# An attention and frequency-mixing layer on one core: the read of the sums of squares, the last iteration's Newton steps and the last sums take other places in VectorE's order

### What does this kernel compute?

```python
def attn(tokens, norm_w, Wq, Wkv, Wout, q_gamma, k_gamma):     # 16 query heads, 8 key heads, 64 wide
    x = rmsnorm(tokens, norm_w)
    q = (x @ Wq).reshape(b, n, 16, 64).transpose(0, 2, 1, 3)
    k, v = halves of x @ Wkv, as 8 heads
    q = l2norm(q) * (q_gamma + 1) * 8                          # l2norm: x / max(norm(x), 1e-12)
    k = l2norm(k) * (k_gamma + 1) * 8
    q = q.reshape(b, 8, 2, n, 64)
    sim = einsum('bhgid,bhjd->bhgij', q, k)
    sim = tanh(sim / 50) * 50 / 8
    attn = softmax(where(causal, -max, sim))
    return einsum('bhgij,bhjd->bhgid', attn, v) -> [b, n, 1024] @ Wout

def ffn(x, w_real, w_imag, bias):                              # 128 x 128 complex weights
    y_freq = einsum('bnd,do->bno', fft(x), w_real + 1j * w_imag)
    return real(ifft(y_freq)) + bias

x = tokens                                                     # 8 x 512 x 128
x = x + layernorm(attn(layernorm(x), ...))
x = x + layernorm(ffn(layernorm(x), ...))
```

### What was edited?

`inverse_norms` is split: the read of the bank into `ssg` becomes `floor_squares`. In iterations that prepare a next batch it is called at the ends of slots 1 and 3 right behind the slot's first sums; in slot 1 that is ahead of the output mix and its statistics (`mix_out`, `y_stats`). In the last iteration the remaining steps of `inverse_norms(7, 1)` move from the start of slot 0 to behind the normalization of pair 1. Behind the last iteration, the sums of the last unit go between the two weighings of the pair before, the last mix goes behind the last inversion, and the second residual of batch 6 goes behind the statistics of the last output projection. The orders of the other engines and of the DMA queue are as before.

```diff
+            def floor_squares(m, group):
+                use = ("ssq", m, group)
+                wait(ve, *written(*use))
+                ve.tensor_scalar(ssg[:], bank_of(*use)[:, 0:P], NORM_FLOOR, None, ALU.max).then_inc(copied(*use)[0], 1)
+
             def inverse_norms(m, group):
...
-                use = ("ssq", m, group)
-                wait(ve, *written(*use))
-                ve.tensor_scalar(ssg[:], bank_of(*use)[:, 0:P], NORM_FLOOR, None, ALU.max).then_inc(copied(*use)[0], 1)
-                wait(ve, *copied(*use))
+                wait(ve, *copied("ssq", m, group))
                 wait(ve, rn_stored, 16 * chain)
                 then(ve.tensor_scalar(ssh[:], ssg[:], -0.5, None, ALU.mult))
...
-            def weigh(b, i):
+            def weigh(b, i, groups=range(G)):
...
-                for g in range(G):
+                for g in groups:
                     wait(ve, av_done, G * n + g + 1)
                     wait(ve, *((last_spread, g + 1) if last else (spread_done[g], 32 * (n + 1))))
                     ve.tensor_tensor(og[g][:], acc[:, g, :], spread[:, g, :], ALU.mult).then_inc(og_done, 1)
+                if G - 1 not in groups:
+                    return
...
             def iteration(b, par, post, late, prep, ahead):
                 p, nb = b - 1, b + 1
                 for i in range(PAIRS):
-                    if i == 0:
+                    if i == 0 and prep:
                         inverse_norms(b, 1)
...
+                    if i == 0 and not prep:
+                        inverse_norms(b, 1)
                     sums(b, G * i)
+                    if prep and i % 2 == 1:
+                        floor_squares(nb, i // 2)
...
             token_stats(1)
+            floor_squares(0, 0)
             inverse_norms(0, 0)
             normalize(0, 0)
+            floor_squares(0, 1)
             batches(iteration)
-            weigh(B - 1, PAIRS - 2)
+            weigh(B - 1, PAIRS - 2, (0,))
             sums(B - 1, UN - 1)
+            weigh(B - 1, PAIRS - 2, (1,))
+            invert(B - 1, PAIRS - 1)
             mix_out(B - 2)
-            invert(B - 1, PAIRS - 1)
             y_stats(B - 2)
             weigh(B - 1, PAIRS - 1)
-            second_residual(B - 2)
             for half in range(2):
                 wait(ve, last_op, half + 1)
                 stats_half(1, half, lambda t: score[0][:, half, (t % 2) * P:(t % 2 + 1) * P])
+            second_residual(B - 2)
             for half in range(2):
                 last_residual(half)
```

### What did one profiled run look like?

The page is one execution under the profiler, slowest core; times in us unless marked ns, Lnnn a source line. Parts: engine busy times, 40 slices in busy tenths (PEclk is TensorE's granted clock), DMA queues, the critical chain, the costliest instruction groups (busy, mean ns, idle before and its releaser), DMA issues.

```text
span 586.3 us, 12037 instructions
## 1 busy us (share of the span) xinstructions
PE 542.5 (93%) x4555; PEld 300.8 (51%) x4555; DVE 427.4 (73%) x1002; ACT 437.3 (75%) x452; POOL 188.9 (32%) x381
## 2 busy tenths in 40 slices
PE   6798999999999899998999899998999989799994
PEld 4343545456554555455455464545454544456563
DVE  3356657786786868767786768867687587878976
ACT  3569888887888688985888678895879868757820
POOL 2204422351423423341323514225242123324433
PEclk9899999999999999998999999999999999989997
DMA  5045143532343134433335324351334332352211
GB/s 166 6 112 127 46 100 90 130 99 67 91 129 103 50 90 107 114 91 92 78 82 130 95 60 112 98 115 46 86 94 112 95 94 81 79 132 77 64 55 36
DMA packets 36339, 53.22 MB, mean 91 GB/s; under 512 B 4273, under 2 KB 23866, under 8 KB 36282
## 3 DMA queue, kind: packets, MB, share of 16 engines
q1 hardware_dynamic: 36282, 52.45, 34.6%
HBM read 47.26 MB, written 5.18 MB: 89 GB/s over the span
## 4 chain that ended last, share of the span: by engine, by line
PE 52%; DVE 23%; issue 7%; ACT 6%; POOL 2%; DMA 2%; SPq 0%; POOLq 0%; DVEq 0%; ACTq 0%
PE acc L420 23%; PE score L402 12%; PE bank L451 5%; PE bank L441 4%; PE bank L359 4%; DVE p_sum L985 3%; DVE p_sum L988 3%; ACT prob L691 3%; DVE ln L921 3%; PE bank L367 2%; ACT prob L697 2%; DVE og L1015 2%; DVE xres L1031 2%; DVE res L1042 1%; DVE yxx L958 1%
## 5 line engine op out<-in xcount | busy, mean ns | idle before, releaser
L816 POOL TENSOR_SCALAR_AFFINE_SELECT prob<-prob 128x256 f32<-128x256 f32 x256 | 117.7, 493 | 299.1 <-ACT prob L697 299.1
L691 ACT ACTIVATE prob<-score 128x768 f32<-128x768 f32 (+1 forms) x192 | 162.9, 882 | 56.9 <-PE score L402 56.1
L402 PE MATMUL score<-raw 64*128 64x512 f32 (+3 forms) x1024 | 165.2, 451 | 3.1 <-ACT prob L691 2.6
L697 ACT ACTIVATE prob<-prob 128x2560 f32<-128x2560 f32 x64 | 150.0, 2344 | 1.0
L420 PE MATMUL acc<-prob,vs 128*64 128x512 f32 (+3 forms) x1024 | 145.1, 436 | 4.0 <-DVE og L1015 3.5
L420 PEld LDWEIGHTS acc<-prob,vs 128*64 128x64 f32 x1024 | 68.5, 137 | 95.0 <-issue 66.5
L359 PE MATMUL bank<-xT,w_c 128*128 128x512 f32 x192 | 98.2, 630 | 14.7 <-DVE ssg L946 11.0
L402 PEld LDWEIGHTS score<-raw 64*128 64x128 f32 x1024 | 86.1, 187 | 48.8 <-issue 32.1
L996 DVE RECIPROCAL rden<-bank 128x128 f32<-128x128 f32 x32 | 30.6, 957 | 71.5 <-PE bank L441 71.4
L646 ACT COPY raw<-bank 128x512 f32<-128x512 f32 x96 | 55.8, 585 | 32.9 <-PE bank L359 32.7
L359 PEld LDWEIGHTS bank<-xT,w_c 128*128 128x128 f32 x192 | 31.0, 188 | 72.0 <-issue 29.0
(11 more groups left out here) (113 smaller groups left out, 460.0 us busy)
## 6 DMA issues: line engine op xcount, KB each, us to landing
scale<-rn_rows SPq DMA_DIRECT2D x64, 384.0 KB, 5.1
spread<-den_rows SPq DMA_DIRECT2D x124, 128.0 KB, 3.1
xin<-in_L_attn_tokens_dram SPq DMA_DIRECT2D x8, 256.0 KB, 5.7
xres<-in_L_attn_tokens_dram SPq DMA_DIRECT2D x8, 256.0 KB, 5.7
den_rows<-rden SPq DMA_DIRECT2D x31, 64.0 KB, 1.6
out_dram<-res SPq DMA_DIRECT2D x7, 256.0 KB, 5.3
rn_rows<-rn SPq DMA_DIRECT2D x16, 64.0 KB
prob<-in_L_attn_Wkv_dram SPq DMA_DIRECT2D x2, 256.0 KB, 4.7
```

The lines of the kernel that those rows point to most:

```text
L402: mm = pe.matmul(s[:, h, at:at + N - j * P], kq[rows, 0, j * P:(j + 1) * P], kq[rows, 1 + g, j * P:N], start=True, stop=True)
L691: act.activation(prob[q % P_BUFS][:, at:at + 2 * w].rearrange("p (g n) -> p g n", g=2), score[(UNITS * k + u) % 2][:, :, 0:w], ACT.Tanh).t ...
L697: act.activation(prob[q % P_BUFS][:], prob[q % P_BUFS][:], ACT.Exp, scale=SOFTCLAMP * DH ** -0.5)\
L816: gp.affine_select(out=blk, in_=blk, compare_op=ALU.is_ge, fill=0.0, base=0, pattern=[[0, 2], [1, P]], channel_multiplier=-1).then_inc(mas ...
```

### How fast was the old version?

| | before |
|---|---|
| time, median of 3 runs | 588.48 us (588.04 to 590.12) |
| the profiled execution's own time | 588.0 us |
| its span | 586.3 us |
| granted TensorE clock, mean | 0.984 |
| TensorE matmul busy | 542.5 us (93%) |
| VectorE busy | 427.4 us (73%) |
| ScalarE busy | 437.3 us (75%) |
| GpSimd busy | 188.9 us (32%) |
| chain that ended last, by engine | PE 52%, DVE 23%, issue 7%, ACT 6%, POOL 2%, DMA 2% |

### Did it help?

Run time went down by 1.1%.

| | before | changed |
|---|---|---|
| time, median of 4 runs each | 589.04 us (588.04 to 590.12) | 582.34 us (582.04 to 582.89) |
| ratio | | 0.9887, 95% interval 0.9866 to 0.9908 |
| span of the profiled execution | 586.3 us | 580.6 us |
| granted TensorE clock, mean | 0.984 | 0.982 |
| TensorE matmul busy | 542.5 us | 542.5 us |

What follows compares the result with a forecast made beforehand. The prediction took TensorE to bound the middle of the kernel, busy 93% of the span. Its terms summed as 588.5 - 10.0 + 5.3 + 0.3 = 584.1 us, range 579.5 to 588.5.

Steps and rivals of the forecast that it cites:

- the early read: Slot 1 of batches 2 to 6: reading the squares earlier regains 10 of TensorE's 11 us of waits, without stalling VectorE.
- the last iteration: Last iteration: late Newton steps hold back denominators in SyncE's queue, so the value products wait, plus 5.3 us.
- the tail: Behind the last iteration: earlier denominators against a second residual put ahead of the first last residual, plus 0.3 us net.
- The chain of the forecast: Last iteration: steps end about 520.2 instead of 511.0, weighing at 533.4, its first half done at 534.0, value products wait.
- the sums' gain in slot 0: Last iteration: TensorE's 4.21 us wait before the denominators; what the sums gain there is lost in the value products' wait.
- nothing behind them gives time back: Last iteration, behind the value products' wait: no time is regained, as TensorE limits there.
- The denominators were to come 0.40 us earlier: Tail: the new order brings the denominators 0.40 us earlier.
- The second residual: Tail: 1.14 us of work now sits between the statistics and the first last residual, where only 0.43 us was idle.

### Why was the prediction right, and where its terms were off?

The prediction gave 584.1 us, 4.4 us less, as the sum of three terms: -10.0 for the early read, +5.3 for the last iteration, +0.3 for the tail. Measured were 582.34 against 589.04 us, 6.7 us less. The direction, the two large mechanisms (a gain by the wait for the bank, a loss by the queue in the last iteration) and the order of their sizes were right. Both large terms were too small, by 3.9 and 2.3 us. That the sum still came within 2.3 us of the measured gain is partly luck, as these two errors have opposite signs.

**The main cause.** The kernel is faster because VectorE reads the sums of squares out of their bank ahead of the output mix and its statistics in slot 1 of batches 2 to 6. TensorE's next projection needs that bank and waited 11.0 us in 5 waits for it; with the earlier read no matmul of the projections waits for it. With this part of the change alone the kernel took 575.76 us against 589.39 us, 13.6 us less. The late Newton steps of the last iteration work against it: alone they took the kernel from 589.39 to 597.11 us, 7.7 us more. The tail's order alone made no difference that can be measured, ratio 1.0002 (0.9975 to 1.0029). The three add up to 5.9 us less; the whole change measured 6.7 us less, and the difference is within what these intervals, of half a per cent to each side, allow.

**The read, forecast -10.0 us, measured 13.9 us in the trace and 13.6 us in the time.** The forecast took the 11.0 us of waits and kept 1.0 us back for what VectorE's order might take. It took nothing: the full 11.0 us came back, and 0.27 us more in each of the five batches, most of it in the projection, which the wait had cut in two, and the output projection behind it. The second thing that the forecast missed is the clock. A wait of 2.35 us in batch 3 of the kernel before was followed by 8 us at a mean granted clock of 0.79, in which the projection and the output projection took 1.5 us longer than in batch 4; batch 3 gained 4.13 us where the four others gained 2.34 to 2.48. The three parts, 11.0, 1.4 and 1.5 us, are the 13.9. Such falls come in some batches and not in others: in three traces with the old place of the read they followed 6 of its 15 waits, 1, 2 and 3 of five, and in three traces with the early read there is none in these places. TensorE's clock has two levels, 1.2 and 2.4 GHz, and a mean of 0.79 over 8 us is a mixture of the two. The Trainium skill, "TensorE: Matmul & The Clock Gate", section "Part 1: The HAM clock gate (the "warmup" mystery)", has the clock set by how busy TensorE was shortly before, and warns that the effect varies from run to run; the traces agree, with falls in batch 3, in 4 and 5, and in 2, 4 and 5 of the same code.

**The last iteration, forecast +5.3 us, measured 7.57 us in the trace.** The chain of the forecast was right step by step up to the value products: the Newton steps end late, the store of the norms goes late, the denominators of batch 6's pair 3 stand behind it in SyncE's queue, and the weighing and the value products wait. It put the value products at 534.0 us, 5.3 us late. In the changed kernel they start at 521.72, and with the 12.80 us by which it had been ahead at the end of the steady part that is 534.5, 5.8 us late. What was left out is again the clock. Behind the wait of 5.81 us TensorE ran at a granted clock of 0.71 and the value products took 6.31 instead of 4.53 us, 1.8 us more; with the late steps alone they took 7.18 us at 0.62. The 5.8 us of later start and these 1.8 us are the 7.6 measured. About a microsecond of such a figure is chance: two kernels whose last iteration is that of the kernel before lost 0.94 and 1.18 us against it in the same place, with the scores behind the same wait of 4.2 us at 2.93 us each time, and 2.16 us in the kernel before.

That it is the queue and not VectorE's own order was tested: with the changed kernel's denominators stored ahead of the norms in that iteration, and nothing else altered, the weighing no longer waited for a transfer, the value products started at 516.11 instead of 521.72, and the time fell from 582.34 to 576.18 us. Even then the late Newton steps brought nothing that can be measured: the early read with the steps at their old place took 575.76 us. They stand ahead of some sums wherever they are put; TensorE waited 4.21 us for those sums in slot 0 before, and 3.28 us for the next ones in slot 1 with the steps moved.

**The forecast that the sums' gain in slot 0 would be lost** held: 1.93 us were gained at the inversion of batch 6's pair 3, and none of it is left behind the value products. That nothing behind them gives time back held as well: 5.23 us ahead at the inversion in slot 2, and 5.23 us in slot 3.

**The tail, forecast +0.3 us, is about 0.0 us once the clock is the same**, below what the times can resolve. The forecast had two terms. The denominators were to come 0.40 us earlier, and came 0.46 us earlier. The second residual, put between the statistics and the first last residual, was to cost 1.14 - 0.43 = 0.71 us; it cost 0.50 us, as TensorE waited 2.63 us for that residual in each of three kernels with the new tail and 2.13 us in each of three with the old one. This term was too large by 0.2 us. In the trace of the changed kernel the tail looks like a gain of 0.4 us (5.23 us ahead before it, 5.7 us at the end), and that is luck: the first last mix matmuls took 0.71 us there and 1.05 us in the kernel before, at a granted clock of 0.77 and 0.68 in 5 us around them. Two other kernels with the old tail had 0.71 us as well, and against those the new tail is 0.5 to 0.6 us longer from the last inversion to the second mix (12.72 and 12.82 us, after 12.20 and 12.21), which takes back what the earlier inversion gives.

### What carries over to other kernels?

Look for a short read that frees a shared PSUM bank and stands behind longer work on its engine. Here a read of 0.28 us stood behind some 2.8 us of other work, and the engine that limits paid 2.2 us for it each time, and in some batches its clock on top. Before work is moved later on one engine, look at what stands behind its result in an in-order transfer queue; here a store of norms that came 9 us later against the work around it held back denominators that had been ready for 10 us. And a wait of the limiting engine costs more than its length when the clock falls behind it: look at the durations of the same instructions after the wait before the wait is priced.

### What did the runs show of the hardware?

- Waits of 2.07 to 2.35 us of TensorE in an otherwise busy stretch were followed by a lower granted clock (0.79 or 0.80 over 8 us) in one batch of five in the kernel before, and in two and three of five in two kernels with the same middle. The length of the wait did not decide it: waits of 2.20 and 2.21 us came with a fall and without, and the one of 2.35 us with one in the kernel before and without in another. Each fall cost 1.35 to 1.6 us in work that otherwise takes about 6 us.
- Where these waits were removed the steady part repeated itself to 0.02 us from one kernel to the next (steps of 2.48, 4.13, 2.47, 2.46, 2.34 and 2.47, 4.12, 2.48, 2.47, 2.33 us), and the four measured times of the kernel with the early read alone lay between 575.18 and 576.62 us. The 13 of the kernel before lay between 587.73 and 593.67 us.
- From the issue of the norms' store to the first weighing with the denominators queued behind it took 14.05 us before, 13.48 us in the changed kernel (507.49 to 520.97) and 12.96 us with the late steps alone (524.54 to 537.50). Of the 13.48 us, 9.05 lie between the issue of the denominators' store and the weighing (511.92 to 520.97), with the loads of the norms and of the residual's tokens in flight.
